# Differential attention: operand stacks in two pair slots, the first stack loaded during the projections, row maxima ordered by attention map

## What was changed

The stacks and the order of the maxima are arranged anew:

- The stacks lie in two slots of two blocks each (`st0`, `st1`) in place of three slots of one. A pair is loaded with 24 transfers of twice the size, and with runs of 1024 bytes in place of 512.
- Slot `st0` is allocated outside the projections, and pair 0 is loaded by SyncE after job 16 of 32, ahead of the later stores. GpSimd sets the rows of ones in the projections, and the block that set `vv` alone is dropped; `vv` is 17 columns wide in place of 32, and the rest of the PV banks is zeroed once.
- The maxima go map by map (a, then t), two in each slot, five slots further ahead; the rows are turned in slot 11 in place of 13. One maximum of a slot stands ahead of its `values`, the other behind.

```diff
-def project_parts(nc, name, c, x_sb, mats, v=None):
+def project_parts(nc, name, c, x_sb, mats, v=None, load_first=None, set_ones=None):
...
+                    if load_first is not None and k == 2 * PER - 1:
+                        for j in range(NS):
+                            sp.wait_ge(stored[j], 16 * (PER // NS))
+                        load_first(sp)
...
+                if set_ones is not None:
+                    pool.wait_ge(rstd_done, 4)
+                    set_ones(pool)
...
-        vv = outer.enter_context(nc.sbuf_tensor(f"{name}_vv", [P, TILES, NH, 32], F32))
-        vv_set = c["sem"](f"{name}_vv_set")
-        with nc.Block() as block:
-            @block.gpsimd
-            def _(pool):
-                pool.memset(vv[:, :, :, HD + 1:32], 0.0).then_inc(vv_set, 1)
-                pool.memset(vv[:, :, :, HD:HD + 1], 1.0).then_inc(vv_set, 1)
-                pool.wait_ge(vv_set, 2)
+        vv = outer.enter_context(nc.sbuf_tensor(f"{name}_vv", [P, TILES, NH, HD + 1], F32))
+        st0 = outer.enter_context(nc.sbuf_tensor(f"{name}_st0", [STACK + 3, 4, NH, 2, T], BF16))
...
+        def load_pair(sp, st, p):
+            for m in range(4):
+                for k, part in enumerate(K_PARTS if m % 2 else Q_PARTS):
+                    sp.dma_start(st[k * HD:(k + 1) * HD, m, :, :, :].rearrange("d h b t -> d h (b t)"),
+                                 parts[m][part, :, 2 * p * T:(2 * p + 2) * T].rearrange("(h d) t -> d h t", d=HD)
+                                 ).then_inc(st_loaded[p % 2][m // 2], 16)
...
-        MAXIMA = [(t, a, hp) for t in range(CH) for a in range(2) for hp in range(NH // 2)]
+        MAXIMA = [(t, a, hp) for a in range(2) for t in range(CH) for hp in range(NH // 2)]
...
-        PER_SLOT = (3, 2, 3, 2, 3, 2, 3, 2, 3, 2, 3, 2, 2)
-        TURN_RES, PROJECT, TURN_MAX = 5, 7, 13
+        LEAD, TURN_RES, PROJECT = 5, 5, 7
+        TURN_MAX = NM // 2 - LEAD
...
-        AHEAD = [("max", 0, k) for k in range(NM)] + [("rows", 0, 0)]
+        AHEAD = [("max", 0, k) for k in range(NM)] + [("rows", 0, 0)] + [("max", 1, k) for k in range(2 * LEAD)]
...
+                ahead, first = (b + 1, 2 * (u + LEAD)) if u + LEAD < NU else (b + 2, 2 * (u + LEAD - NU))
+                if ahead < B:
+                    here += [("max", ahead, first), ("max", ahead, first + 1)]
                 if b + 1 < B and u == TURN_MAX:
-                    here.append(("rows", b + 1, 0))
+                    here.insert(0, ("rows", b + 1, 0))
...
-                load(0)
-                load(1)
+                load_pair(sp, st[1], 1)
                 load_rows(0)
-                for b in range(B):
-                    if b + 2 < B:
-                        if b:
-                            sp.wait_ge(scored, b * NU)
-                        load(b + 2)
-                    if b + 1 < B:
-                        load_rows(b + 1)
+                for b in range(1, B):
+                    load_rows(b)
+                    if b % 2 == 0 and b + 2 < B:
+                        sp.wait_ge(scored, b * NU)
+                        load_pair(sp, st[(b // 2 + 1) % 2], b // 2 + 1)
...
-                        mm = pe.matmul(PV[gr % 2][k * 32:(k + 1) * 32, quad % 2 * T:(quad % 2 + 1) * T],
+                        mm = pe.matmul(PV[gr % 2][k * 32:k * 32 + HD + 1, quad % 2 * T:(quad % 2 + 1) * T],
...
                     if g + 1 < ALL:
                         scores(g + 1)
+                    for item in IN_SLOT[g][:1]:
+                        through(item)
                     if 0 < g <= ALL:
                         values(g - 1)
+                    for item in IN_SLOT[g][1:]:
+                        through(item)
                     if g >= 6 and g % 4 == 2 and g // 4 - 1 < B * NG_:
                         turn_acc(g // 4 - 1)
-                    for item in IN_SLOT[g]:
-                        through(item)
```

More of the change, by code:

```diff
@@ L2444, in attn1, with set_ones, attn1_main @@
     with ExitStack() as outer:
-        vv = outer.enter_context(nc.sbuf_tensor(f"{name}_vv", [P, TILES, NH, 32], F32))
-        vv_set = c["sem"](f"{name}_vv_set")
-        with nc.Block() as block:
-            @block.gpsimd
-            def _(pool):
-                pool.memset(vv[:, :, :, HD + 1:32], 0.0).then_inc(vv_set, 1)
-                pool.memset(vv[:, :, :, HD:HD + 1], 1.0).then_inc(vv_set, 1)
-                pool.wait_ge(vv_set, 2)
+        vv = outer.enter_context(nc.sbuf_tensor(f"{name}_vv", [P, TILES, NH, HD + 1], F32))
+        st0 = outer.enter_context(nc.sbuf_tensor(f"{name}_st0", [STACK + 3, 4, NH, 2, T], BF16))
+        set_ = c["sem"](f"{name}_set")
+        st_loaded = [[c["sem"](f"{name}_st_loaded{k}{a}") for a in range(2)] for k in range(2)]
+        def load_pair(sp, st, p):
[4 more added lines that the diff above has]
+                                 ).then_inc(st_loaded[p % 2][m // 2], 16)
+        def set_ones(pool):
+            pool.memset(vv[:, :, :, HD:HD + 1], 1.0).then_inc(set_, 1)
+            pool.wait_ge(set_, 1)
+            pool.memset(st0[STACK:STACK + 3, 1:4:2, :, :, :], 1.0).then_inc(set_, 1)
+            pool.wait_ge(set_, 2)
         project_parts(nc, name + "_pp", c, x_sb, [(ins["a1_" + m], None, parts[i]) for i, m in enumerate(MATS)],
-                      (ins["a1_v"], lambda t: vv[:, t, :, 0:HD]))
-        attn1_main(nc, name, c, x_sb, vv, ins, parts)
-def attn1_main(nc, name, c, x_sb, vv, ins, parts):
+                      (ins["a1_v"], lambda t: vv[:, t, :, 0:HD]), lambda sp: load_pair(sp, st0, 0), set_ones)
+        attn1_main(nc, name, c, x_sb, vv, st0, st_loaded, load_pair, ins)
+def attn1_main(nc, name, c, x_sb, vv, st0, st_loaded, load_pair, ins):
     with ExitStack() as ctx:
@@ L2464, in attn1_main @@
         FULL = STACK + 3
-        NST, NE_ = 3, 3
+        NE_ = 3
         wo = sb("wo", [P, KT, D])
         lam = sb("lam", [P, NH])
-        st = sb("st", [FULL, NST, 4, NH, T], BF16)
+        st = [st0, sb("st1", [FULL, 4, NH, 2, T], BF16)]
         mx = sb("mx", [P, 2, CH, 2 * NH])
@@ L2480, in attn1_main @@
         loaded, ones_set, lam_set = sem("loaded"), sem("ones_set"), sem("lam_set")
-        st_loaded = [sem(f"st_loaded{k}") for k in range(NST)]
-        row_loaded = [sem(f"row_loaded{k}") for k in range(NST)]
+        row_loaded = [sem(f"row_loaded{k}") for k in range(2)]
         mb_done, mb_taken, mstep, mparts_done = sem("mb_done"), sem("mb_taken"), sem("mstep"), sem("mparts_done")
@@ L2490, in attn1_main @@
         ALL = B * NU
-        MAXIMA = [(t, a, hp) for t in range(CH) for a in range(2) for hp in range(NH // 2)]
+        MAXIMA = [(t, a, hp) for a in range(2) for t in range(CH) for hp in range(NH // 2)]
         NM = len(MAXIMA)
-        PER_SLOT = (3, 2, 3, 2, 3, 2, 3, 2, 3, 2, 3, 2, 2)
-        TURN_RES, PROJECT, TURN_MAX = 5, 7, 13
-        AHEAD = [("max", 0, k) for k in range(NM)] + [("rows", 0, 0)]
-        IN_SLOT = {}
+        LEAD, TURN_RES, PROJECT = 5, 5, 7
+        TURN_MAX = NM // 2 - LEAD
+        AHEAD = [("max", 0, k) for k in range(NM)] + [("rows", 0, 0)] + [("max", 1, k) for k in range(2 * LEAD)]
+        IN_SLOT = {g: [] for g in range((B + 1) * NU)}
         for b in range(B + 1):
-            k = 0
             for u in range(NU):
[L2502 to L2505, removed]
+                here = IN_SLOT[b * NU + u]
+                ahead, first = (b + 1, 2 * (u + LEAD)) if u + LEAD < NU else (b + 2, 2 * (u + LEAD - NU))
+                if ahead < B:
+                    here += [("max", ahead, first), ("max", ahead, first + 1)]
                 if b + 1 < B and u == TURN_MAX:
-                    here.append(("rows", b + 1, 0))
+                    here.insert(0, ("rows", b + 1, 0))
                 if b and u == TURN_RES:
@@ L2511, in attn1_main @@
                     here.append(("out", b - 1, 0))
-                IN_SLOT[b * NU + u] = here
         ORDER = {}
@@ L2521, in _ @@
                 sp.dma_start(lam[:, :], ins["a1_lam"].partition_broadcast(P)).then_inc(loaded, 16)
[L2523 to L2528, removed]
                 def load_rows(b):
@@ L2533, in load_rows @@
                         for k in range(3):
-                            sp.dma_start(st[STACK + k:STACK + k + 1, b % NST, 2 * a, :, :],
-                                         mparts[a * NH:(a + 1) * NH, k, :]).then_inc(row_loaded[b % NST], 16)
-                load(0)
-                load(1)
+                            sp.dma_start(st[b // 2 % 2][STACK + k:STACK + k + 1, 2 * a, :, b % 2, :],
+                                         mparts[a * NH:(a + 1) * NH, k, :]).then_inc(row_loaded[b % 2], 16)
+                load_pair(sp, st[1], 1)
                 load_rows(0)
-                for b in range(B):
-                    if b + 2 < B:
-                        if b:
-                            sp.wait_ge(scored, b * NU)
-                        load(b + 2)
-                    if b + 1 < B:
-                        load_rows(b + 1)
```

(28 more changed lines are left out.)

## What the kernel has to compute

```python
def _L1_attn_ref(x, q1_w, k1_w, q2_w, k2_w, v_w, o_w, lambda_param):   # x is layer-normed
    q1 = _heads(x @ q1_w.T, B, S)          # B = 8, NUM_HEADS = 16, S = 256, HEAD_DIM = 16
    ...                                    # k1, q2, k2, v in the same way
    attn1 = softmax(einsum('bhqd,bhkd->bhqk', q1, k1) / scale)
    attn2 = softmax(einsum('bhqd,bhkd->bhqk', q2, k2) / scale)
    out = einsum('bhqk,bhkd->bhqd', attn1 - lam * attn2, v)
    return out.transpose(0, 2, 1, 3).reshape(B, S, D_MODEL) @ o_w.T
```

## The kernel as it stood

| | |
|---|---|
| median of three executions | 4769.55 us |
| the profiled execution, its span | 4771.74 us, 4770.0 us |
| TensorE busy, granted clock over the span | 3722.4 us (78%), 0.891 |
| VectorE busy | 2960.0 us (62%) |
| ScalarE busy | 1930.4 us (40%) |
| DMA packets, and those under 2 KB | 561130, 480256 |

### Its profile

How to read it: one execution, slowest core, us unless ns; L and a number is a source line. 1 busy time by engine, 2 the same in 40 slices (tenths; PEclk the granted TensorE clock), 3 DMA queues, 4 the chain that set the end, 5 groups by cost and what they waited for, 6 DMA issues and landing times. The chain is left out here.

```text
span 4770.0 us, 79687 instructions
## 1 busy us (share of the span) xinstructions
PE 3722.4 (78%) x30460; PEld 2342.4 (49%) x30460; DVE 2960.0 (62%) x5432; ACT 1930.4 (40%) x3805; POOL 1296.3 (27%) x1260
## 2 busy tenths in 40 slices
PE   3999999829999999999488888883865775566554
PEld 2544444428877878777234444432532342444433
DVE  2799999955555555554456666652255563999722
ACT  3655555514444444444144454551232443222211
POOL 0344444445555555554100000003121000000022
PEclk9999999959999999999788898985986886888777
DMA  2555555443444444442675566724249641111123
GB/s 66 177 171 194 174 176 192 149 152 122 132 128 129 121 132 132 123 128 77 119 102 83 83 98 96 96 28 145 86 136 111 66 44 60 55 55 55 53 80 95
DMA packets 561130, 527.51 MB, mean 111 GB/s; under 512 B 304248, under 2 KB 480256, under 8 KB 543360
## 3 DMA queue, kind: packets, MB, share of 16 engines
q1 hardware_dynamic: 554624, 505.79, 43.3%
q0 software_dynamic: 6144, 16.79, 1.1%
HBM read 339.85 MB, written 187.31 MB: 111 GB/s over the span
## 5 line engine op out<-in xcount | busy, mean ns | idle before, releaser
L2268 ACT ACTIVATE xat_ex<-xat_SC 128x1024 f32<-128x1024 f32 (+1 forms) x416 | 426.0, 1024 | 476.9 <-PE xat_SC L2179 461.7
L1079 DVE SCALAR_TENSOR_TENSOR gdn_f_cv<-gdn_f_PJ,gdn_f_cw,gdn_f_cv 128x510 f32<-128x510 f32 (+2 forms) x768 | 523.6, 736 | 69.1 <-ACT gdn_f_cv L1031 69.1
L967 PE MATMUL gdn_f_PJ<-gdn_f_wq,gdn_xnT 128*64 128x256 f32 x4096 | 487.5, 386 | 56.8 <-DVE gdn_f_cv L1079 35.5
L2328 DVE TENSOR_SCALAR xat_ex<-xat_ex,xat_high 128x1024 f32<-128x1024 f32 (+1 forms) x416 | 308.3, 749 | 214.6 <-ACT xat_ex L2268 212.5
L967 PEld LDWEIGHTS gdn_f_PJ<-gdn_f_wq,gdn_xnT 128*64 128x64 f32 x4096 | 278.4, 137 | 311.3 <-DVE gdn_f_cv L1079 100.5
L2179 PE MATMUL xat_SC<-xat_qst,xat_kst 96*128 96x256 bf16 (+1 forms) x1664 | 271.1, 289 | 90.5 <-DMA xat_kst<-xat_k_parts 90.3
L1031 ACT ACTIVATE gdn_f_cv<-gdn_f_PJ,gdn_f_cw 128x512 f32<-128x512 f32 x256 | 175.6, 686 | 333.1 <-PE gdn_f_PJ L967 333.1
L2200 PE MATMUL xat_PV<-xat_ex,xat_vv 128*17 128x256 f32 (+1 forms) x3328 | 279.3, 410 | 24.1 <-DVE xat_ex L2328 24.1
L2179 PEld LDWEIGHTS xat_SC<-xat_qst,xat_kst 96*128 96x128 bf16 (+1 forms) x1664 | 150.9, 103 | 261.8 <-issue 131.7
L978 PE MATMUL gdn_f_ZB<-gdn_f_wz,gdn_xnT 128*128 128x512 f32 x512 | 253.9, 618 | 0.0
L1506 PE MATMUL gdn_m_bank<-gdn_m_wo,gdn_m_ogT 128*128 128x256 f32 x1024 | 250.2, 388 | 0.7 <-ACT gdn_m_ogT L1613 0.7
(11 more groups left out here) (367 smaller groups left out, 8397.3 us busy)
## 6 DMA issues: line engine op xcount, KB each, us to landing
gdn_kqv_d<-gdn_f_kqv SPq DMA_DIRECT2D x64, 1024.0 KB, 7.1
gdn_m_kqv<-gdn_kqv_d SPq DMA_DIRECT2D x64, 1024.0 KB, 5.2
xat_kst<-xat_k_parts SPq DMA_DIRECT2D x144, 256.0 KB, 10.1
gdn_sz_d<-gdn_f_sz SPq DMA_DIRECT2D x64, 512.0 KB, 3.6
gdn_m_gcb<-gdn_gc_rows SPq DMA_DIRECT2D x128, 256.0 KB, 4.3
gdn_m_sz<-gdn_sz_d SPq DMA_DIRECT2D x64, 512.0 KB, 3.4
xat_k_parts<-xat_parts SPq DMA_DIRECT2D x24, 768.0 KB, 3.9
gdn_f_wq<-in_gdn_wq SPq DMA_DIRECT2D x8, 1536.0 KB, 7.8
```

Of the source, the lines that this page charges most:

```text
L967: mm = pe.matmul(PJ[q % NPJ][64 * m:64 * m + 64, k, :], xnT[:, kt, t0:t0 + 64], wq[:, g % 2, kt, which, m * T:(m + 1) * T], start=(kt == 0 ...
L1079: ins_ = dve.scalar_tensor_tensor(out=cv[:, q % NPJ, :, s:T], in0=PJ[q % NPJ][:, :, 0:T - s], scalar=cw[:, g, e, j:j + 1], in1=cv[:, q % N ...
L2268: act.activation(ex[0:r, g % NE_, :, :], SC[g % 2][0:r, :, :], ACT.Exp, scale=0.25).then_inc(exped, 1)
L2328: dve.tensor_scalar(e, e, float(np.exp(-CLIP)), high[0:r, b, j:j + 1], ALU.max, ALU.min).then_inc(clipped, 1)
```

## Timing with the edit

Slower: a run takes 0.52% more time than it did.

The changed kernel takes 4798.57 us (median; 4785.68 to 4804.6): 1.0052 of the kernel before, 95% interval 1.0034 to 1.007. It is slower by about 25 us by the ratio (29 us by the medians), where 52 us less were forecast. The profiled execution took 4804.6 us, with a span of 4802.9 us.

The account below looks back on a forecast made before the run. Attention after the projections was held by the first stack's load, waits for row maxima's transfers and waits for maximum banks, with neither TensorE nor VectorE full. Front -23, blocks -43, dropped block -4, projections +18: -52 us, 4718 us, range 4692 to 4746.

Parts of the forecast that it names:

- The load of a pair: 25 us: First pair's 6.3 MB, ahead of later stores in the same queue: 25 us, with runs twice as long.
- The projections lose 18 us: Projections: four part buffers cover 9 us of the load; about 16 us of stall, about 2 us from the lower clock.
- The front gains 23 us: Before the first score: the 25.6 us wait goes; ten maxima stand ahead but cover the rows' transfer, about 7 us.
- The blocks gain 43 us, at 36 us a block: Eight blocks: earlier rows and two maxima per slot hide most waits; 5 to 6 us saved each, near TensorE's busy time.
- The dropped block that only set memory: 4 us: Dropping the block that only sets memory gives about 4 us.
- The way to slower that was named: Pair takes twice 25.6 us, projections stall 42, rows of blocks 1, 3, 5 come 18 late: +26 us, 4796; slower 0.05.

## Looking back

### Why the prediction was wrong

The main cause is the load of the stack pairs. It was estimated at 25 us and takes 53 to 56 us, and the projections' stores and the row maxima's transfers that come meanwhile are late; with the same 6.3 MB written to 48, 32 and 16 partitions a transfer in place of 16 the kernel takes 4715.0 us, 0.9869 of the kernel before, where the change as made stands at 1.0052. The order of the features in memory, which was changed for this, does nothing by itself: with it and 16 partitions a transfer the ratio is 1.0035. That these wider loads end at 4715.0 us, close to the 4718 us forecast, is luck: a load still takes 33 to 36 us, the front gains 13 us rather than 23, the projections lose 41.5 us rather than 18, and the blocks gain 74 us rather than 43.

- **The load of a pair: 25 us, what half of the bytes took before, because its runs are twice as long.** This step failed. The kernel before had loaded 3.15 MB (24 transfers of 128 KB) in 25.6 us, about 123 GB/s; the length of the runs was taken for the limit without a row that showed it. 25 us for 6.29 MB would be 252 GB/s, while in those 25.6 us the engines, at a share of 1.16, had moved 144 GB/s with all that was under way. With runs of 1024 bytes they moved 112 to 119 GB/s. What holds these loads is the 16 partitions that each transfer writes: 24 transfers to 48, 32 and 16 partitions moved 192 GB/s in the projections, 24 transfers to 16 partitions in the same memory order 114 GB/s.
- **The projections lose 18 us.** They lost 63.1 us (70.0 to 133.1 us). The mechanism was right: stores behind the load, four buffers, then a stall. TensorE's idle time there was 48.2 us in place of 16. A further 11.6 us come from GpSimd, whose 13.8 us of setting ones stopped VectorE's normalisations ahead of the first jobs; the sum had no term for this. Set after 20 jobs instead, beside subtractions and copies that kept their 0.69 and 0.42 us, the ones cost nothing that shows, and the projections took 121.5 us.
- **The front gains 23 us.** From the last projection to the first score it took 65.1 us where it had taken 63.4. The load of pair 1 runs there for over 50 us, and the rows of block 0, ready at 3677 us, landed at 3697.7 us. This step failed too: the sum had priced the load of pair 0 alone, and took 7 us for the rows. GpSimd's second setting of ones also held up a small VectorE operation on 128x16 elements (10.16 us) and the first maxima behind it; before, that had happened while all waited for the load. Since the load landed later still, it did not set the end there.
- **The blocks gain 43 us, at 36 us a block.** They gained 30.7 us, and the new order of the maxima is worth more than was thought: with the loads to 48, 32 and 16 partitions the eight blocks take 257.7 us, 32.2 us each, and TensorE is busy in 236 of these 257 us. The narrow loads of the change as made cost 43 us of that again: TensorE waits 20.7 and 18.8 us for the rows of blocks 3 and 5, maxima wait twice for the stack itself (11.0 us), and TensorE's granted clock is 0.50, the lower of its two levels, in the 4 us behind each of the waits for rows (0.88 over the blocks, 0.94 with the wider loads).
- **The dropped block that only set memory: 4 us.** This held: from the first gather of the stage ahead to the projections' first statistics it is 48.6 us where it was 52.9, 4.3 us less. That the projections began 3.1 us earlier shows it less well, as that gather itself starts anywhere from 3433.4 to 3443.7 us in the profiled executions of the eight kernels, which do the same up to there.
- **The way to slower that was named** (a pair takes twice as long; 4796 us) is what happened, at 4798.6 us, and it had been folded into a chance of 5%. That its sum came so close is in part luck, since its parts differ: the projections lost 63.1 rather than 42 us, two blocks rather than three had late rows, and the front, which it let gain, gained nothing.

That transfers were late only because of the queue's order is not borne out. With the rows on ScalarE's queue they still took 16.5 to 18 us under a load (ratio 1.0004), and with the first load on GpSimd's queue the projections still took 116.0 us (0.9998).

One thing stays open: loads with runs of 512 bytes, before, also into 16 partitions a transfer, moved 144 GB/s in their first stretch, more than the 112 to 119 GB/s of the longer runs. No run here separates the length of the runs from what else differs there, so why 16 partitions hold a load to this rate is not shown.

### What to carry to other kernels

A load's time is not read from its bytes and runs alone: look at the rate that transfers of the same shape reached, and when the DMA share is full at a low GB/s, ask how many partitions each transfer writes before asking for longer runs. Whatever is moved off one wait and into another stage's time must be priced with the transfers that the other stage needs meanwhile, and another queue need not help much: here it was worth 23 to 26 us by the ratios, the wider transfers 87 us. A setting of memory that cost nothing while all waited can stop some of VectorE's work once that wait is gone.

### What the runs showed of the hardware

- The same 6.3 MB with runs of 1024 bytes: 112 to 119 GB/s into 16 partitions a transfer, 176 to 192 GB/s into 48, 32 and 16, both with the DMA engines' share at 1.13 to 1.16. The share did not tell the two rates apart.
- Six transfers of 8 KB, issued from a queue with nothing ahead of them, took 16.5 to 18 us under such a load, up to 14.8 us for a single one; the median of one over all blocks is 2.0 us.
- While GpSimd set 3 x 16384 elements (13.8 us), four normalisations of VectorE took 15.20 us in place of 1.38 us, while subtractions and copies beside the same work kept 0.69 and 0.42 us. The Trainium skill, page "SBUF — State Buffer", section "SBUF: two separate sides", says that GpSimd and certain VectorE operations, those in a 2-port performance mode among them, take a shared pair of ports for a whole instruction, and the other fully blocks meanwhile. That the normalisations stopped and the others did not fits this; no run shows in which mode an operation ran.
